# An audio tower in one launch: VectorE's normalisations, shifts and router logits in other forms

## What was changed

The two normalisations become scalar_tensor_tensor instructions, with the reciprocal deviation as a second tensor operand of stride zero in place of a second scalar. The shift and the deviation plus one are made in every other step for two sequences. The router logits of four steps go to four places in PSUM and are read by one instruction every fourth step; the waits of TensorE and of the routing are counted accordingly.

```diff
--- before.py
+++ after.py
@@ -90,6 +90,7 @@
 SMALL_FIRST, SMALL_LAST = -6, BATCH + 7
 LN_FIRST, LN_LAST = -5, BATCH + 4
 NORM_LAG = 2
+LOGIT_RING = 4
 
 
 def is_group(g, only):
@@ -200,7 +201,7 @@
         var_eps = sb("var_eps", [SEQ, 2, 2, 2])
         rstd = sb("rstd", [SEQ, 2 * NORM_LAG, 2])
         shift1 = sb("shift1", [SEQ, BATCH])
-        rstd1 = sb("rstd1", [SEQ, 2])
+        rstd1 = sb("rstd1", [SEQ, 2 * NORM_LAG])
         xn = sb("xn", [SEQ, 2, D])
         xn2 = sb("xn2", [SEQ, 2, D])
         cm3 = sb("cm3", [P, 2, 3, SEQ])
@@ -321,7 +322,8 @@
         vT_ps = act_ps[:, 3 * SEQ:4 * SEQ]
         v_ps = proj_ps[0:SEQ, 2 * SEQ:2 * SEQ + D]
         h_tok_ps = [dve_ps[0:SEQ, i * D:(i + 1) * D] for i in range(3)]
-        wo_ps, logit_ps = dve_ps[0:SEQ, 3 * D:4 * D], o_ps[0:SEQ, logits_at:logits_at + LOGITS]
+        wo_ps, logit_ps = dve_ps[0:SEQ, 3 * D:4 * D], o_ps[0:SEQ, logits_at:logits_at + LOGIT_RING * LOGITS].rearrange("p (k l) -> p k l", l=LOGITS)
+        assert logits_at + LOGIT_RING * LOGITS <= 512
         o_cm_ps = o_ps[:, 0:2 * SEQ].rearrange("p (s i) -> p s i", s=2)
         o_tok_ps = o_ps[0:SEQ, 0:2 * D].rearrange("p (h e) -> p h e", e=32)
 
@@ -892,7 +894,8 @@
                     need(pe, small_read, n + 3)
                     need(pe, stats1_done, n + 5)
                     need(pe, h1_done, n - 5)
-                    need(pe, logits_done, n - 9)
+                    if ok(n - 9) and (n - 9) % LOGIT_RING == LOGIT_RING - 1:
+                        pe.wait_ge(logits_done, (n - 9) // LOGIT_RING + 1)
                     if counted(g, v - 1):
                         pe.wait_ge(counts_read, g + 1)
                     if counted(g, v):
@@ -907,7 +910,7 @@
                     if todo[1]:
                         mm = pe.matmul(wo_ps, cm3[:, (u - 1) % 2, 1, :], wo_sb, start=True, stop=True)
                     if todo[2]:
-                        mm = pe.matmul(logit_ps, cm3[:, (u - 1) % 2, 2, :], route_sb[:], start=True, stop=True)
+                        mm = pe.matmul(logit_ps[:, (n - 8) % LOGIT_RING, :], cm3[:, (u - 1) % 2, 2, :], route_sb[:], start=True, stop=True)
                     mm.then_inc(small_done, 1)
 
             steps(pe, step, unrolled=True)
@@ -962,7 +965,7 @@
                     product(gate_ps[c % 2], w_part_of(u % SLOTS, 0, c), x, True, True).then_inc(gate_done, 1)
                     product(up_ps[c % 2], w_part_of(u % SLOTS, 1, c), x, True, True).then_inc(up_done, 1)
                     if is_tile_no(t, 0) and c == 0:
-                        need(pe, logits_done, BATCH - 1)
+                        pe.wait_ge(logits_done, BATCH // LOGIT_RING)
                         counts(LAST)
                     if is_tile_no(t, 0) and c == 1:
                         pe.wait_ge(counts_read, ROUTES)
@@ -1139,9 +1142,10 @@
                     nc.vector.scalar_tensor_tensor(out=h1, in0=wo_ps, scalar=shift1[:, ds(n - 5, 1)], in1=h1,
                                                    op0=ALU.add, op1=ALU.add).then_inc(h1_done, 1)
                     need(dve, h1_done, n - 5)
-                if has3:
-                    nc.vector.tensor_tensor(logits[:, (u - 9) % R, :], logit_ps,
-                                            route_b, ALU.add).then_inc(logits_done, 1)
+                if has3 and (n - 9) % LOGIT_RING == LOGIT_RING - 1:
+                    first = (n - 9) % R - (LOGIT_RING - 1)
+                    nc.vector.tensor_tensor(logits[:, first:first + LOGIT_RING, :], logit_ps,
+                                            route_b.unsqueeze(1).broadcast_to([SEQ, LOGIT_RING, LOGITS]), ALU.add).then_inc(logits_done, 1)
 
                 if counted(g, v - 1):
                     read_counts(g)
@@ -1181,23 +1185,27 @@
                     need_norm(dve, n)
                 if has1:
                     h_tok = h_tok_ps[n % 3]
-                    nc.vector.scalar_tensor_tensor(out=shift1[:, n + 3:n + 4], in0=mv[:, then, 0, 0:1], scalar=-1.0, in1=rstd[:, then, 0:1],
-                                                   op0=ALU.mult, op1=ALU.mult)
-                    nc.vector.tensor_scalar(rstd1[:, p:p + 1], rstd[:, then, 0:1], 1.0, None, ALU.add).then_inc(shift1_done, 1)
+                    if (n + 3) % NORM_LAG == 0:
+                        pair = slice(then, then + NORM_LAG)
+                        nc.vector.scalar_tensor_tensor(out=shift1[:, n + 3:n + 3 + NORM_LAG], in0=mv[:, pair, 0, 0], scalar=-1.0,
+                                                       in1=rstd[:, pair, 0], op0=ALU.mult, op1=ALU.mult)
+                        nc.vector.tensor_scalar(rstd1[:, pair], rstd[:, pair, 0], 1.0, None, ALU.add).then_inc(shift1_done, 1)
                 need_step(dve, tr3_done, n - 2, TR3_FIRST, TR3_LAST)
                 if has1:
-                    nc.vector.tensor_scalar(xn[:, x, :], h_tok, mv[:, then, 0, 0:1], rstd[:, then, 0:1],
-                                            ALU.subtract, ALU.mult).then_inc(xn_ready, 1)
+                    nc.vector.scalar_tensor_tensor(out=xn[:, x, :], in0=h_tok, scalar=mv[:, then, 0, 0:1],
+                                                   in1=rstd[:, then, 0:1].broadcast_to([SEQ, D]),
+                                                   op0=ALU.subtract, op1=ALU.mult).then_inc(xn_ready, 1)
                 if old2:
                     if ok(n - 9):
                         dve.wait_ge(row_landed[(n - 9) % 2], rows_landed(n - 9, (n - 9) % 2))
-                    nc.vector.tensor_scalar(xn2[:, r2, :], resid[:, n - 7, :], mv[:, then, 1, 0:1], rstd[:, then, 1:2],
-                                            ALU.subtract, ALU.mult).then_inc(xn2_ready, 1)
+                    nc.vector.scalar_tensor_tensor(out=xn2[:, r2, :], in0=resid[:, n - 7, :], scalar=mv[:, then, 1, 0:1],
+                                                   in1=rstd[:, then, 1:2].broadcast_to([SEQ, D]),
+                                                   op0=ALU.subtract, op1=ALU.mult).then_inc(xn2_ready, 1)
                 if has1:
 
 
-                    need(dve, shift1_done, n + 3)
-                    nc.vector.scalar_tensor_tensor(out=resid[:, n + 3, :], in0=h_tok, scalar=rstd1[:, p:p + 1], in1=bo_row,
+                    dve.wait_ge(shift1_done, (n + 3) // NORM_LAG + 1)
+                    nc.vector.scalar_tensor_tensor(out=resid[:, n + 3, :], in0=h_tok, scalar=rstd1[:, then:then + 1], in1=bo_row,
                                                    op0=ALU.mult, op1=ALU.add).then_inc(small_read, 1)
 
                 if ok(n + 2):
@@ -1253,7 +1261,7 @@
                 if which == 0:
 
                     lg = logits[:].rearrange("p b (q i) -> p (b q) i", i=4)
-                    dve.wait_ge(logits_done, g * R + R)
+                    dve.wait_ge(logits_done, (g + 1) * (R // LOGIT_RING))
                     link(nc.vector.tensor_reduce(pmax[:], lg, AX.X, ALU.max))
                     nc.vector.tensor_tensor(prob, lg, over(pmax[:]), ALU.subtract).then_inc(less_ready, 1)
                 if which == 1:
```

## The computation

```
h = tok_ref(x)                                  # 64 x 121 x 128, batch norm over all tokens
h = h + attn_ref(layernorm(h))                  # 8 heads of 16, scores q.v, + its own input
xf = layernorm(h)
gp = softmax(xf @ Wr + br)                      # 4 groups, best 2, top-p 0.9
ep = softmax(einsum('nd,gde->nge', xf, Wgate) + bgate)   # 4 experts in each, best 2, top-p
out = sum over e of tw[:, e] * ((silu(xf @ W1[e]) * (xf @ W3[e])) @ W2[e])
return h + out
```

## Baseline

| | value |
|---|---|
| median of three | 947.02 us |
| the profiled execution's own time, and its span | 944.89 us, 943.1 us |
| busy share of the span: TensorE, VectorE, ScalarE, GpSimd | 79%, 79%, 63%, 58% |
| VectorE busy in 220 to 260 us, 300 to 340 us, 380 to 420 us | 37.95, 37.27, 37.05 of 40 us |
| ScalarE busy in the same stretches | 34.07, 36.52, 34.27 of 40 us |
| TensorE busy in the same stretches | 31.85, 31.68, 32.32 of 40 us |
| granted TensorE clock in the same stretches | 0.96, 1.00, 0.96 |
| steps begun in 120 to 420 us (L1135) | 49, so 6.1 us a step |
| L1176 in that stretch, mean of one | 1156 ns |

### One profiled run, no edit

One profiled execution on the slowest core, in us unless ns is written; L12 is line 12 of the kernel. 1 busy time (PEld: TensorE's weight loads), 2 busy tenths in 40 slices (PEclk: granted clock), 3 DMA queues, 4 the chain that ended last, 5 costly groups with the idle time before them and its releaser, 6 DMA issues.

```text
span 943.1 us, 17696 instructions
## 1 busy us (share of the span) xinstructions
PE 746.1 (79%) x4744; PEld 560.0 (59%) x4744; DVE 749.0 (79%) x2169; ACT 590.7 (63%) x1510; POOL 546.9 (58%) x614
## 2 busy tenths in 40 slices
PE   6957888878787878888622899999999999998300
PEld 2325666666566656666521678888788888886200
DVE  0458898999999999999783688888788888887386
ACT  1337998979797989897501456666565666665200
POOL 2057655127777767877777777877444545453500
PEclk9978999999999999999855899999999999999755
DMA  9878754448332323232346998778767676663199
GB/s 219 349 318 320 267 194 181 177 148 279 103 87 60 88 57 85 65 98 62 82 131 236 365 327 275 248 271 357 295 205 261 208 258 220 240 237 144 58 425 392
DMA packets 59860, 197.81 MB, mean 210 GB/s; under 512 B 13331, under 2 KB 30284, under 8 KB 52620
## 3 DMA queue, kind: packets, MB, share of 16 engines
q1 hardware_dynamic: 42556, 166.25, 49.5%
q0 software_dynamic: 17232, 30.70, 10.6%
HBM read 111.64 MB, written 81.24 MB: 205 GB/s over the span
## 4 chain that ended last, share of the span: by engine, by line
PE 43%; DVE 25%; ACT 9%; DMA 7%; issue 7%; POOL 5%; SPq 1%; DVEq 0%; POOLq 0%; ACTq 0%
DVE row_low L1176 5%; DMA resid<-planes 4%; ACT probs L1020 4%; PE scores_ps L920 4%; PE pt_ps L920 4%; PE scores_ps L921 4%; PE scores_ps L919 4%; PE pt_ps L921 3%; POOL routed L769 3%; PE pt_ps L919 3%; PE proj_ps L812 2%; PE dve_ps L812 2%; ACT v_heads L1049 2%; PE o_ps L921 2%; PE act_ps L933 2%
## 5 line engine op out<-in xcount | busy, mean ns | idle before, releaser
L769 POOL DMA_INDIRECT routed<-rows_all,slots x256 | 266.7, 1042 | 81.7 <-issue 81.7
L787 POOL DMA_INDIRECT planes<-resid,out_ids x152 | 159.1, 1046 | 40.6 <-issue 35.8
L1066 ACT ACTIVATE hid_hi<-resid 128x512 fp32r<-128x512 f32 x152 | 96.2, 633 | 111.0 <-DVE resid L1488 111.0
L1020 ACT ACTIVATE probs<-scores_ps,row_low 121x121 f32<-121x121 f32 x512 | 137.9, 408 | 1.9 <-DVE row_low L1176 1.6
L1488 DVE TENSOR_TENSOR resid<-resid,pt_ps 128x512 f32<-128x512 f32 x152 | 104.4, 687 | 38.9 <-PE pt_ps L921 30.4
L1453 DVE TENSOR_TENSOR hid_lo<-resid,hid_hi 128x512 fp32r<-128x512 f32 x152 | 105.5, 694 | 21.2 <-ACT hid_hi L1066 17.5
L1085 ACT ACTIVATE resid<-scores_ps 128x512 f32<-128x512 f32 x152 | 90.8, 598 | 34.7 <-PE scores_ps L921 33.0
L1049 ACT ACTIVATE v_heads<-act_ps,bv_heads,head_mask 128x121 f32<-128x121 f32 x256 | 101.9, 573 | 0.0
L840 PE MATMUL scores_ps<-v_heads,q_cm 64*121 64x484 f32 x256 | 70.6, 622 | 25.4 <-ACT probs L1020 25.4
L1176 DVE TENSOR_REDUCE row_low<-scores_ps 121x8 f32<-121x968 f32 x64 | 74.1, 1158 | 5.1 <-PE scores_ps L840 4.6
L865 PE MATMUL pt_ps<-ident,probs 121*121 121x121 f32 x512 | 75.7, 294 | 0.0
(11 more groups left out here) (220 smaller groups left out, 1927.0 us busy)
## 6 DMA issues: line engine op xcount, KB each, us to landing
w_slot<-halves_w SPq DMA_DIRECT2D x39, 1536.0 KB, 7.1
halves_w<-w_slot SPq DMA_DIRECT2D x14, 1536.0 KB, 6.0
rows_all<-routed SPq DMA_DIRECT2D x39, 328.0 KB, 6.8
planes<-zeros SPq DMA_DIRECT2D x12, 968.0 KB
w_raw<-expert_w SPq DMA_DIRECT2D x11, 768.0 KB, 8.4
conv_in<-planes SPq DMA_DIRECT2D x8, 968.0 KB, 13.4
resid<-planes SPq DMA_DIRECT2D x8, 968.0 KB, 18.4
routed<-pad_rows SPq DMA_DIRECT2D x16, 328.0 KB, 9.3
```

The lines of the kernel that those rows point to most:

```text
L769: pool.indirect_dma_start(out=routed, out_offset=bass.IndirectOffsetOnAxis(ap=slots[:, g, i:i + 1], axis=0), in_=rows[:, g * R + i % R, :] ...
L787: pool.indirect_dma_start(out=planes, out_offset=bass.IndirectOffsetOnAxis(ap=out_ids[:, at, s:s + 1], axis=0), in_=y_rows[:, at, s, :], i ...
L1020: ex = nc.scalar.activation(probs[:, u % 2, h, :], scores_ps[0:SEQ, h // 4, (h % 4) * SEQ:(h % 4 + 1) * SEQ], ACT.Exp, bias=row_low[:, u % ...
L1066: nc.scalar.activation(hid_hi[:, c, :], hid[:, c % 2, :], ACT.Copy).then_inc(hid_hi_done, 1)
```

## Measured

The kernel now needs 0.57% less time.

| | before | after |
|---|---|---|
| median of four, us | 946.65 (944.49 to 948.98) | 940.56 (939.90 to 944.43) |
| the profiled execution's own time, and its span, us | 944.89, 943.1 | 944.43, 942.7 |

The ratio is 0.9943 with a 95% interval of 0.9916 to 0.997: 5.4 us faster, between 2.8 and 8.0. The two profiled executions lie only 0.5 us apart; the one of after was the slowest of its four. So the traces are read here by stretches and not by their ends.

The account below looks back on a forecast made before the run. The prediction took VectorE to bound the stage of steps, ScalarE close behind: 0.20 us a step over about 62 steps is 12 us, times 0.7 is 8.5 us, giving 938.5 us, range 932.5 to 944.5.

Parts of the forecast that it names:

- What each part saves on VectorE: Stage of steps: first normalisation 0.06 us, second nothing, shift with deviation 0.06, logits 0.06; 0.18 us a step.
- The allowance of 0.02 us for a smoother second normalisation: VectorE's steps: the second normalisation's irregular duration perhaps smoothed, taking the saving from 0.18 to 0.20 us a step.
- VectorE leads and ScalarE is close behind, so 0.7 gets through: Stage of steps: waits for TensorE and ScalarE's 5.5 us a step let 0.7 of 12 us through, 8.5 us.
- The expert stage starts that much earlier.: Passage from steps to experts: the expert stage starts 8.5 us earlier and is itself unchanged.
- spread the gain evenly over the steps: Stage of steps: 0.20 us saved a step over about 62 steps, 12 us of VectorE's work.
- The way to the other side: Both normalisations: stride-zero operand slows each 0.10 us, net loss 5 us, 952 us; slower by over 0.3% given 0.05.

Follow-up runs that it names:

- the repeated run: The changed kernel run again with no edit, for a second profile: 941.14 us over six runs, ratio 0.9943 to the kernel before.

## Afterwards

### Why the prediction was right in its range, and where a step failed

The main cause of the gain is that VectorE's steps, with 0.185 us less of work in each, bring forward the first of GpSimd's scatters (indirect DMAs that write the routed rows) by 3.1 us and cut GpSimd's waits for VectorE behind it by 1.9. What cut the gain down is GpSimd itself: the 192 scatters that the first expert tiles need run back to back through two thirds of the stage of steps and set when the experts start. Means of two profiles of each kernel: VectorE's 64 steps, from the first to the last row minima (an instruction that VectorE runs once in each step), went from 381.6 to 374.6 us, 7.1 us less; from the first row minima to the experts' first product it was 434.9 and then 430.1 us, 4.8 us less. The time fell from 946.65 to 940.56 us, and in a second set of runs to 941.14 at the same ratio, 0.9943.

- **What each part saves on VectorE.** The prediction read it from distances between starts and had 0.18 us a step. Measured: the first normalisation went from 0.32 to 0.26 us, the second from 0.26 to 0.26 or 0.27, shift with deviation from 0.13 us every step to 0.13 every other, the logits from 0.10 us every step to 0.16 every fourth. The sum is 0.185. This step held. The allowance of 0.02 us for a smoother second normalisation did not show: its starts lie no closer than before, and with its old form alone put back the kernel took 940.47 us (ratio 0.9955, 0.9933 to 0.9976), against 941.14 with the new form.
- **VectorE leads and ScalarE is close behind, so 0.7 gets through.** 7.1 us of 63 x 0.185 = 11.7 us is 0.6. Waits for TensorE at a step's start rose from 12 in 300 us to 22, as forecast; that ScalarE stands behind them was not tested, and TensorE's own waits for ScalarE's exponentials hardly changed (40 and 17.0 us before, 44 and 18.0 us after). Over the 32 steps from the 25th row minima on, 198.9 us became 195.7 (means of two profiles), 3.2 us of 5.9. In one group of eight steps, 49.35 us before and 48.82 after, the five with the long routing parts gave 0.51 us and the other three, where VectorE waits for TensorE at the start, 0.02.
- **"The expert stage starts that much earlier."** This is the step that failed. The prediction had the last step hand over to the experts; what hands over is the 192nd scatter of GpSimd. From the first scatter to the 192nd, 294.6 us, it was occupied for 292, and it waited for VectorE 2.3 and 5.0 us in two profiles of the kernel before, 1.8 and 1.7 after. Its busy time of 77% there hid that, since 0.30 us of issue per scatter is not counted as busy. Behind the 192nd scatter its data land, the experts' first rows are loaded, and TensorE, idle for 21 us by then, begins. Taking another 18 us of VectorE's work out of the steps behind the first scatter brought the experts' first product only 2.0 us nearer, with no wait of GpSimd for VectorE left; putting 21.5 us of work on GpSimd made the kernel 17.9 us slower (958.41 against 940.53 us in the profiled executions).
- **So the gain has two sources.** Ahead of the first scatter 129.4 us became 126.3 (means of two), 3.1 us. Behind it 295.4 became 293.7, 1.8 us, and GpSimd's waits for VectorE fell by 1.9 in the same profiles. With the normalisations' and shifts' old forms put back in the early steps alone, and the logits still read by fours, the first scatter came 128.8 us after the first row minima, and the kernel took 945.29 us; with them put back in the late steps alone, the scatters' stretch took 296.8 us and the kernel 945.27 us. All nine profiles part the same way: to the first scatter 128.8 to 129.8 us in the three with the old forms in the early steps and 125.8 to 126.8 in the six others; from there to the 192nd 294.6 to 296.8 us in the three with the old forms in the late steps, and 293.4 to 293.8 in four with the new ones there (one of them with the old second normalisation); the other two had work taken out or added in that stretch.
- **The early gain comes nearly in one piece.** The prediction spread the gain evenly over the steps. Of the 3.1 us, 2.4 lie in the eight steps from the 9th to the 17th row minima, where 0.185 us a step would give 1.5. There a step of 8 us, for some 5.3, comes twice in each of the three profiles with the old forms in the early steps and once in each of the six others. In every one of them a VectorE instruction of 0.27 us takes 1.8 us beside a GpSimd instruction that splits expert weights and began 0.1 us ahead of it, and the second normalisation is late by 1 us or more. So the early steps gain for the most part by one long step less, and not by 0.185 us each. This is read from nine traces; no run moved the splitting of the weights, so what makes the long step rarer is not shown.
- **The way to the other side**, a stride-zero operand that slows both normalisations by 0.10 us each: it slowed neither.

What stays open: the new forms undone in either half of the steps cost 4.1 us in the time each, together more than the whole gain, while the profiles of those two runs show 1.5 and 2.6 us up to the experts' first product. The ratios are 0.9985 (0.9969 to 1.0002) and 0.9997 (0.998 to 1.0015) against 0.9943 (0.992 to 0.9966), so both losses are clear of the noise and their sizes are not. One profile each says little of a median: that of the early steps began its steps 2.2 us later than that of the repeated run, ahead of the change, and that of the late steps was with 942.74 us the fastest of its ten. In the latter the longer part was GpSimd's own instructions, two reciprocal deviations at 1.94 us for 1.04, each beginning as VectorE started a tensor_tensor of 640 elements from two SBUF inputs. The Trainium skill ("SBUF — State Buffer", section "Who interferes with whom") says that a VectorE instruction with two SBUF inputs contends with a GpSimd instruction that reads SBUF, and that the one that issues second is blocked; the trace agrees that they meet, 0.9 us more beside a neighbour of 0.81, but there GpSimd's instruction had begun 0.23 us ahead of VectorE's, and was still the one that ran long. Beside the splitting of the weights the trace agrees in the order too: VectorE's instruction began 0.1 us behind GpSimd's and took 1.83 us for 0.27. Whether the change's timing makes such meetings rarer, or one profile of each shows chance, was not settled.

The same section of that page of the Trainium skill names tensor_scalar among the instructions that can take the shared ports. Putting it back, from SBUF to SBUF, in the second normalisation made the scatters' stretch 293.4 us, against 293.6 and 293.7 with the new form, which also reads two SBUF inputs; so no difference between the two shows here.

The predicted time was 938.5 us, in a range of 932.5 to 944.5, and the measured 940.56. The forecast gain was 8.5 us, the measured 6.1 by the medians and 5.4 by the ratio: the experts' start came 4.8 us sooner in the profiles. Of the 3.7 us that it fell short of the forecast, 1.4 lie in VectorE's own steps (7.1 us for 8.5), and 2.3 in the passage from these steps to the experts' start, the term that the prediction had at one to one. The range, 12 us wide, was wide enough to cover that miss.

### What to carry to other kernels

Before a saving on the busiest engine is carried to the end, find the event that starts the next stage and follow back what it waits for; here it was an indirect DMA on an engine with 77% of busy time that had waited 2 to 5 us in 295. Count the issue time of DMA instructions as occupied time of the engine that issues them. When an engine runs without a gap behind a first event, only what brings that first event forward, or fills its few waits, is gained. Look also for single long steps: a small saving can decide whether two engines' instructions meet, and then it is worth more or less than its own size.

### What the runs showed of the hardware

- For 121 partitions of 128 fp32 elements, VectorE is held 0.32 us by a tensor_scalar from PSUM with two per-partition scalars and 0.26 us by a scalar_tensor_tensor with one scalar and a stride-zero tensor from SBUF. From SBUF to SBUF both held it 0.26 to 0.27 us. The Trainium skill ("VectorE: DVE Perf Modes", section "The perf-mode tier table (the rule you actually need)") gives tensor_scalar in fp32 from SBUF twice the basic rate at 2048 elements; at 128 elements no run here shows an advantage of it.
- Two elements for one in the tiny shift instructions cost nothing measurable (0.06 + 0.07 us against 0.07 + 0.06), and 80 columns out of PSUM for 20 cost 0.06 us more (0.16 against 0.10).
- An indirect DMA of 121 rows held GpSimd 1.01 us and another 0.30 us passed before the next began; a power of 121x4 elements held it 1.04 us, and 0.72 for 121x2.
- A VectorE tensor_tensor of two SBUF inputs of 128x121 elements, 0.27 us otherwise, took 1.82 to 1.84 us where it began 0.1 us behind a GpSimd tensor_tensor of 128x768 elements, which took its usual 1.81 us.
- Between two profiles of one kernel the first row minima moved by 2.4 and 2.5 us (78.0 and 75.6, 78.5 and 76.0), and the experts' part by 3 us (431.5 and 434.6), each as much as half of the effect studied or more. Distances between landmarks in one trace varied less: 129.1 and 129.7, 126.8 and 125.9 us to the first scatter.
